# Spreading the experts' factors by transfers instead of by matmuls in a mixture-of-experts layer on Trainium2

## The chip, the cores and the metric

The kernel runs on one core of a Trainium2 chip. The metric is the device time of one execution in microseconds (us); lower is better. The engines are TensorE (PE in the profile; PEld is its weight load), VectorE (DVE), ScalarE (ACT), GpSimd (POOL) and SyncE (SP), whose queue issues most of the DMA transfers. Each engine works through its own list of instructions in order; they meet only through semaphores. SBUF is the working memory of 128 partitions, PSUM the eight banks (2 KB per partition each) that TensorE writes.

## The reference

Two layers with gates are computed on `x` (8 sequences, 128 tokens, width 256). The change touches only the last sublayer, a mixture of eight experts with top-2 routing and a shared expert:

```
logits = x @ gate_w.T;  probs = softmax(logits);  top_w, top_i = top_k(probs, 2)
combine = the two weights, divided by their sum, at the two experts (8 per token)
h = silu(x @ w_gate[e]) * (x @ w_up[e])            # hidden width 176 per expert
moe = sum over e of (h @ w_down[e]) * combine[e]
sh  = silu(x @ sw_gate) * (x @ sw_up)              # hidden width 704
out = x + tanh(g) * (moe + (sh @ sw_down) * sigmoid(x @ shared_gate_w))
```

Before it stand the convolution sublayer, a quantised dense sublayer and the cross attention.

## The kernel before

The hidden units of all experts and of the shared expert are laid side by side: 8 x 176 + 704 = 2112 units, cut into 17 chunks of 128 (`NCH`), the last one half full. A chunk holds one or two owners (expert 0 to 7, or 8 for the shared one). The 1024 tokens are two groups of 512. A *step* is one chunk with one token group, numbered n = 8 i + m: in round i the four chunks 4 i to 4 i + 3 run with the first token group (m = 0 to 3), then with the second (m = 4 to 7). So there are steps 0 to 31; the half chunk 16 is done for both groups at once as step 32.

In a step TensorE computes the products "gate" and "up" (`products`, 12 matmuls of 512 columns, since every operand is split into a high and a low part), and a third array of the same shape: the factor of each hidden unit and token, that is the routing weight of the unit's owner (`factors`, one matmul of a 0/1 selection matrix with the turned routing weights `CBT`). These take three of four PSUM banks (4 to 7) in turn. ScalarE applies SiLU to gate (`act_silu`), VectorE multiplies by up and then by the factor (`multiply_gates`), ScalarE rounds the result to its high part (`act_hi`), VectorE computes the low part (`low_hidden`), and TensorE adds 12 down matmuls of 256 columns (`down`) into the banks 0 to 3, which hold the output until the end. TensorE runs the products and factors of step n + 1 before the down matmuls of step n (`pe_chunks`).

The weights of a chunk arrive as 128 x 896 values (gate, up, down, selection matrix) in one of two buffers `WST` by `load_w` on SyncE; ScalarE rounds them to the high part (`split_w`, into four buffers `WHI`, one for each chunk of a round), GpSimd subtracts for the low part (`split_low`). `load_w(c)` waits until chunk c - 2 is split. The order on every engine is written out by hand or by loops over rounds.

The routing weights per token, `CB`, are turned by TensorE into bank 3 (`turn_weights`, one for each token group), from where VectorE takes a high and a low part into `CBT` (`split_weights`). Bank 3 is then used again: by `turn_x` in the first group, and by `clear(1)`, which opens the accumulation, in the second.

Of the kernel before, what the change touches and what calls it, by code (L numbers as in the profile page):

```python
# [10 lines left out]
B, TOK, L = 8, 128, 256  # L11
NH0, HD0 = 16, 8
NH1, HD1 = 16, 8
NE, EI, SI = 8, 176, 704
NI = NE * EI + SI
NCH = -(-NI // 128)
WCOLS = 2 * 128 + 2 * 128 + L + 128
# [9 lines left out]
def flamingo_program(nc, x, ctx, ctxT, mask, maskT, kpad, skip, gains, kern, biasq, wqkvT, bqk, bv,  # L27
# [5 lines left out]
    with stack:  # L33
# [3 lines left out]
        def sem(name):  # L37
            return stack.enter_context(nc.semaphore(name))
# [54 lines left out]
        def flat(t):  # L93
            return t.rearrange("p a b l -> p (a b l)")
# [37 lines left out]
        HLO = [flat(KS[r][:, :, :, :])[:, 1024:1536] for r in range(2)]  # L132
        CBT = [flat(QS[t][:, :, :, :])[:, 1536:2048] for t in range(2)]
        ZR = flat(KS[0][:, :, :, :])[:, 1536:2048]
        R1, R2 = (QF[:, c:c + 256].rearrange("p (b i j) -> p b i j", b=B // 2, i=NE) for c in (1536, 1792))
        rt = sb("rt", [128, 2, NE + 1])
        LG = sb("LG", [128, B, NE + 1])
# [11 lines left out]
        def scratch(name, shape):  # L149
            return nc.dram_tensor(name, shape, f32, kind="Internal").ap()  # L150
# [2 lines left out]
        ak_dram = scratch("ak_dram", [8, B, L])  # L153
        od_dram = scratch("od_dram", [B, 4, 2, 2, 16, L])
        rd_dram = scratch("rd_dram", [B, NH1, L])


        names = """ctx_in cr_in ct_in consts_in kern_in attn_in msk_in mask_in router_in
# [4 lines left out]
            s_ps s_used nm_done aux_ps q2_done e_ps p_done pv_done ov_done od_out rc_done rd_out  # L163
            side_done parts_done swap_done sums_done ready
            x3_done xt_ps xt_done xth_done xtl_done l_ps l_done l_exp cb_done
            cbt_ps cbt_done cbt_zero whi_done wlo_done
            guc_g guc_u guc_c sil_done t_done h_done hhi_done hlo_done down_half down_done y_done out_done""".split()
        S = {n: sem(n) for n in names}
        x_in = [sem(f"x_in{j}") for j in range(2)]
        T_in = [sem(f"T_in{j}") for j in range(4)]  # L170
        q_in = [sem(f"q_in{j}") for j in range(4)]
        w_in = [sem(f"w_in{j}") for j in range(2)]
        vn_in = [sem(f"vn_in{j}") for j in range(2)]
        dc_in = [sem(f"dc_in{j}") for j in range(2)]
        rd_in = [sem(f"rd_in{j}") for j in range(2)]
# [8 lines left out]
        def after(eng, ins, name, n):  # L184

            ins.then_inc(S[name], 1)
            eng.wait_ge(S[name], n)
# [10 lines left out]

        def turn_bank(use):
            return (4, 5, 7)[use % 3]  # L200

        def places(o):
            return o // 4, (o // 2) % 2, 2 * (o % 2)
# [25 lines left out]
        def _(sp):  # L229
# [56 lines left out]
            def load_w(c, r, first=False):  # L286

                if not first:
                    sp.wait_ge(S["whi_done"], c - 1)
                    sp.wait_ge(S["wlo_done"], c - 1)  # L290
                sp.dma_start(WST[r], wpack[ds(c, 1), :, :].rearrange("c p n -> (c p) n")).then_inc(w_in[r], 16)

            def regroup(b):

# [26 lines left out]
                if b > BD - 3:  # L321
                    load_w(b - BD + 4, b % 2)
            give_back(BD - 1)
            with sp.Fori(1, NCH // 4) as i:
                for r in range(4):
                    load_w(4 * i + r, r % 2)
            sp.wait_ge(S["whi_done"], NCH - 2)
            sp.wait_ge(S["wlo_done"], NCH - 2)
            for rows, cols in ((slice(0, 128), slice(0, 512)), (slice(0, 64), slice(512, 768)), (slice(64, 128), slice(512, 768)),
                               (slice(0, 128), slice(768, WCOLS))):  # L330
                src = slice(0, 64) if rows.start else rows
                sp.dma_start(WST[0][rows, cols], wpack[NCH - 1, src, cols]).then_inc(w_in[0], 16)
            for n, b in enumerate((0, 4, 2, 6)):
                sp.wait_ge(S["y_done"], 2 * n + 2)
                sp.dma_start(out[b:b + 2].rearrange("b p l -> p b l"), X[:, b:b + 2, :]).then_inc(S["out_done"], 16)
# [4 lines left out]
        def _(act):  # L340
# [139 lines left out]
            def turned_high(n, b):  # L480
                act.wait_ge(S["xt_done"], n)
                act.activation(XTH[:, :, b, :], XT[:, :, b, :], ACT.Copy).then_inc(S["xth_done"], 1)

            def split_w(i, r):

                act.wait_ge(w_in[r % 2], 16 * (2 * i + r // 2) + (64 if isinstance(i, int) and i == NCH // 4 else 16))
                if isinstance(i, int) and i == 0:
                    act.wait_ge(S["e_ps"], 8 * NO)
                    act.wait_ge(S["whi_done"], 3)
                else:  # L490
                    act.wait_ge(S["down_done"], 8 * i + r - 3)
                act.activation(WHI[r], WST[r % 2], ACT.Copy).then_inc(S["whi_done"], 1)  # L492

            def act_silu(i, m):

                n = 8 * i + m
                act.wait_ge(S["guc_g"], n + 1)
                need(act, "t_done", n - 1)
                act.activation(SIL[m % 2], PS[:, 4 + (3 * m) % 4, :], ACT.Silu).then_inc(S["sil_done"], 1)

            def act_hi(i, m):
                n = 8 * i + m
                act.wait_ge(S["h_done"], n + 1)
                need(act, "down_done", n - 1)
                act.activation(HHI[m % 2], HH[m % 2], ACT.Copy).then_inc(S["hhi_done"], 1)  # L505

            def act_chunks(i, first=False, last=False):
                for m in range(8):
                    if first and m == 0:
                        split_w(0, 3)  # L510
                    elif m < 2 and not first:
                        split_w(i, m + 2)
                    elif m == 6 or (m == 7 and not last):
                        split_w(i + 1, m - 6)
                    if first and m == 3:
                        router_exp(1)
                    act_silu(i, m)
                    if first and m in (1, 2):
                        turned_high(m + 1, slice(4, 7) if m == 1 else slice(7, 8))
                    act_hi(i, m)  # L520

            act_chunks(0, first=True)
# [188 lines left out]
        def _(dve):  # L711
# [311 lines left out]
            def multiply_gates(i, m):  # L1023

                n = 8 * i + m
                dve.wait_ge(S["sil_done"], n + 1)
                dve.wait_ge(S["guc_u"], n + 1)
                after(dve, dve.tensor_tensor(TU[m % 2], SIL[m % 2], PS[:, 4 + (3 * m + 1) % 4, :], ALU.mult), "t_done", n + 1)  # L1028
                dve.wait_ge(S["guc_c"], n + 1)
                need(dve, "hlo_done", n - 1)  # L1030
                dve.tensor_tensor(HH[m % 2], TU[m % 2], PS[:, 4 + (3 * m + 2) % 4, :], ALU.mult).then_inc(S["h_done"], 1)  # L1031

            def low_hidden(i, m):

# [50 lines left out]
        def _(pe):  # L1085
# [245 lines left out]
            def turn_x(parts, signal=True):  # L1331
                for k, b, dst in parts:
                    pe.wait_ge(S["xn_done"], 3 * B + b + 1)
                    last = pe.transpose(dst, XN[:, b, k * 128:(k + 1) * 128], ident[:, :])
                if signal:
                    last.then_inc(S["xt_ps"], 1)

            def place(c):
                return banks(2, 2)[:, c * 128:c * 128 + 128]
# [14 lines left out]
            def clear(t):  # L1354
                for n in range(2 * t, 2 * t + 2):
                    mm(PS[:, n, :], ZR[:, 0:128], ZR, start=True, stop=False, skip_group_check=True)

            def gate_up(i, m, t):
                products(i, m, t)
                factors(i, m, t)  # L1360

            def products(i, m, t):

                n, r = 8 * i + m, m % 4 if t == m // 4 else 0
                xh, xl = token_group(XTH, t), token_group(XTL, t)
                if t == 0:
                    pe.wait_ge(S["whi_done"], 4 * i + r + 1)
                    pe.wait_ge(S["wlo_done"], 4 * i + r + 1)
                for part, ready, count, signal in ((0, "h_done", n - 1, "guc_g"), (1, "sil_done", n, "guc_u")):
                    need(pe, ready, count)  # L1370
                    o = PS[:, 4 + (3 * m + part) % 4, :]
                    for k in range(2):
                        c = slice(256 * part + 128 * k, 256 * part + 128 * k + 128)
                        mm(o, WHI[r][:, c], xh[:, k, :, :], start=(k == 0), stop=False)  # L1374
                        mm(o, WHI[r][:, c], xl[:, k, :, :], start=False, stop=False)  # L1375
                        last = mm(o, WLO[r][:, c], xh[:, k, :, :], start=False, stop=(k == 1))  # L1376
                    last.then_inc(S[signal], 1)

            def factors(i, m, t):
                n, r = 8 * i + m, m % 4 if t == m // 4 else 0  # L1380
                need(pe, "t_done", n)
                mm(PS[:, 4 + (3 * m + 2) % 4, :], WHI[r][:, 768:896], CBT[t], start=True, stop=True).then_inc(S["guc_c"], 1)

            def down(i, m, t):
                n, r = 8 * i + m, m % 4 if t == m // 4 else 0
# [30 lines left out]
            products(0, 1, 0)  # L1416
            pe.wait_ge(S["cbt_done"], 2)
            factors(0, 0, 0)
            turn_x([(k, b, place(3 * k + b - 4)) for k in range(2) for b in range(4, 7)])
            factors(0, 1, 0)  # L1420
            down(0, 0, 0)
# [8 lines left out]
            products(0, 4, 1)  # L1430
            down(0, 3, 0)
            pe.wait_ge(S["cbt_done"], 4)
            clear(1)
            factors(0, 4, 1)
            for m in range(4, 8):
# [93 lines left out]
```

## Time and profile before

| | us |
|---|---|
| median of three runs | 390.4 (389.51 to 390.79) |
| profiled execution | 391.5 |
| its span | 389.7 |
| TensorE busy | 359.5 (92%) |
| VectorE busy | 280.5 (72%) |
| ScalarE busy | 171.1 (44%) |
| GpSimd busy | 145.5 (37%) |
| granted TensorE clock, mean | 0.966 |

The span is the time from the first to the last instruction in one profiled execution. Busy time of matmuls overlaps, so the busy share of TensorE alone does not say how close it is to its best; the starts in the timeline do. The expert part takes the last 160 us or so; steps 8 to 31 lie between about 270 and 376 us.

### The profile page before, as it was taken

Reading aid. Unit: us, or ns where it says so; the run is one execution under the profiler, and the core shown is the slowest. Engines: PE = TensorE matmul, PEld = TensorE weight load, DVE = VectorE, ACT = ScalarE, POOL = GpSimd, SP = SyncE. Lnnn points to the kernel's source line nnn. Section 1 sums busy time; section 2 is a strip of 40 time slices with the busy share of each in tenths; the row PEclk is TensorE's granted clock in tenths of the full one; section 3 lists DMA queues with packets and bytes.
Section 4 is the critical chain, followed back from the end, with each engine's and each line's share of the span. In section 5 each row is a group of like instructions: output and inputs, shape, how many; then the busy total and the mean of one; then the engine's idle time right before and its main releaser. Section 6 shows DMA issues by size and latency. Waiting matters only on the chain.

```text
span 389.7 us, 6580 instructions
## 1 busy us (share of the span) xinstructions
PE 359.5 (92%) x2410; PEld 248.4 (64%) x2414; DVE 280.5 (72%) x435; ACT 171.1 (44%) x308; POOL 145.5 (37%) x165
## 2 busy tenths in 40 slices
PE   6999999858579999999999977999999999999993
PEld 4644445624123666666765555888888888888863
DVE  4999998998876999999996686764454445444445
ACT  3500003654123598888887433534324522443320
POOL 1685896650222001266554964204201410330100
PEclk9899999978989999999998889999999999999998
DMA  7816223370046101111132210003300310120003
GB/s 272 267 40 189 48 74 94 128 286 0 1 164 217 41 8 37 46 58 58 45 103 82 62 41 6 2 0 98 95 2 12 126 50 0 50 93 0 2 0 108
DMA packets 21099, 29.27 MB, mean 75 GB/s; under 512 B 4424, under 2 KB 14160, under 8 KB 20944
## 3 DMA queue, kind: packets, MB, share of 16 engines
q1 hardware_dynamic: 20064, 28.37, 22.9%
q10 hardware_dynamic: 1008, 0.54, 0.5%
q8 instruction: 17, 0.28, 0.3%
q14 instruction: 10, 0.08, 0.1%
HBM read 19.76 MB, written 2.85 MB: 58 GB/s over the span
## 4 chain that ended last, share of the span: by engine, by line
PE 65%; DVE 18%; DMA 7%; POOL 4%; issue 3%; SPq 1%; ACT 1%; DVEq 0%; POOLq 0%
PE PS L1374 7%; PE PS L1375 7%; PE PS L1376 7%; PE PS L1278 5%; PE PS L1263 4%; PE PS L1393 4%; PE PS L1392 4%; PE PS L1391 4%; PE PS L1224 4%; PE PS L1174 3%; PE PS L1123 2%; PE PS L1124 2%; PE PS L1127 2%; DMA VA<-ctxT_in 2%; DVE negm L927 2%
## 5 line engine op out<-in xcount | busy, mean ns | idle before, releaser
L927 DVE TENSOR_REDUCE negm<-PS 128x4 f32<-128x1024 f32 x64 | 75.2, 1217 | 6.7 <-PE PS L1224 6.7
L651 POOL TENSOR_TENSOR KS<-C,QS 128x768 fp32r<-128x768 f32 x17 | 31.3, 1843 | 100.6 <-ACT QS L492 100.4
L505 ACT ACTIVATE QS<-osb 128x512 fp32r<-128x512 f32 x33 | 20.8, 631 | 79.0 <-DVE osb L1031 79.0
L1028 DVE TENSOR_TENSOR KVP<-KVP,PS 128x512 f32<-128x512 f32 x33 | 22.7, 688 | 44.8 <-PE PS L1376 42.2
L1374 PE MATMUL PS<-HI,QS 128*128 128x512 f32 x128 | 51.3, 401 | 0.5 <-DVE FX L943 0.5
L1375 PE MATMUL PS<-LO,QS 128*128 128x512 f32 x128 | 50.7, 396 | 0.0
L1376 PE MATMUL PS<-HI,KS 128*128 128x512 f32 x128 | 50.3, 393 | 0.0
L1391 PE MATMUL PS<-QS 128*128 128x256 f32 x128 | 36.3, 284 | 2.3 <-DVE KS L1038 2.3
L1038 DVE TENSOR_TENSOR KS<-osb,QS 128x512 fp32r<-128x512 f32 x33 | 22.8, 691 | 21.6 <-ACT QS L505 21.6
L440 ACT ACTIVATE KVP<-PS 128x512 f32<-128x512 f32 x64 | 34.1, 599 | 8.5 <-PE PS L1263 7.5
L1174 PE MATMUL PS<-kq,identb 128*128 128x512 bf16 x114 | 31.2, 417 | 5.6 <-DVE small L741 4.2
L1392 PE MATMUL PS<-KS,QS 128*128 128x256 f32 x128 | 36.2, 283 | 0.0
L1393 PE MATMUL PS<-QS,KS 128*128 128x256 f32 x128 | 36.2, 283 | 0.0
L1224 PE MATMUL PS<-KS,QS 32*128 32x256 f32 x256 | 34.9, 305 | 1.1 <-DVE negm L927 1.1
L1263 PE MATMUL PS<-Q,KS 32*128 32x256 f32 x256 | 34.8, 329 | 0.9 <-ACT KVP L440 0.7
L557 POOL TENSOR_TENSOR KVP<-VT,VA 128x1024 f32<-128x1024 f32 x15 | 31.1, 2077 | 8.4 <-PE PS L1127 8.3
L1263 PEld LDWEIGHTS PS<-Q,KS 32*128 32x128 f32 x256 | 22.8, 188 | 16.2 <-issue 7.3
L1224 PEld LDWEIGHTS PS<-KS,QS 32*128 32x128 f32 x256 | 25.2, 183 | 5.1 <-DVE negm L927 3.3
L1374 PEld LDWEIGHTS PS<-HI,QS 128*128 128x128 f32 x128 | 24.5, 192 | 5.6 <-DVE FX L943 0.9
L1376 PEld LDWEIGHTS PS<-HI,KS 128*128 128x128 f32 x128 | 24.4, 190 | 5.4
L1391 PEld LDWEIGHTS PS<-QS 128*128 128x128 f32 x128 | 24.4, 191 | 4.5 <-issue 3.4
L1375 PEld LDWEIGHTS PS<-LO,QS 128*128 128x128 f32 x128 | 24.6, 192 | 4.0
(213 smaller groups left out, 704.6 us busy)
## 6 DMA issues: line engine op xcount, KB each, us to landing
C<-wpack_in SPq DMA_DIRECT2D x16, 448.0 KB, 3.2
KS<-KVP SPq DMA_DIRECT2D x12, 256.0 KB, 2.7
T<-kpad_in SPq DMA_DIRECT2D x16, 128.0 KB, 3.1
QS<-HI SPq DMA_DIRECT2D x8, 256.0 KB, 2.7
od_dram<-T SPq DMA_DIRECT2D x12, 128.0 KB
X<-x_in SPq DMA_DIRECT2D x2, 512.0 KB, 5.2
VA<-ctxT_in SPq DMA_DIRECT2D x1, 1024.0 KB, 8.4
C<-ctx_in SPq DMA_DIRECT2D x1, 1024.0 KB, 7.0
```

What stands on the lines that cost most here:

```text
L440: act.activation(PR[o % 2][i], PS[:, turn_bank(use_of_score(o, i)), :], ACT.Exp).then_inc(S["p_done"], 1)
L651: pool.tensor_tensor(WLO[r], WST[r % 2][:, 0:768], WHI[r][:, 0:768].bitcast(f32), ALU.subtract).then_inc(S["wlo_done"], 1)
L927: dve.tensor_reduce(negm[:, o % 2, p // 2, g:g + 2, :], banks(g, 2).rearrange("p (g h s) -> p g h s", g=2, h=2), AX.X, ALU.max, negate=Tru ...
L1174: mm(PS[:, bank, :], identb[:, :], kq[:, :, :].rearrange("p k f -> p (k f)"), start=True, stop=True)
L1224: last = mm(PS[:, g, half * L:(half + 1) * L], QS[j][rows, a, b2, half * 128:(half + 1) * 128], KS[j][rows, a, b2, :], start=True, stop=True)
L1263: last = mm(PS[:, bank, k * L:(k + 1) * L], KS[j][rows, a0 + a, b2, k * 128:(k + 1) * 128], Q2[rows, o % 2, a, :], start=True, stop=True)
L1374: mm(o, WHI[r][:, c], xh[:, k, :, :], start=(k == 0), stop=False)
L1375: mm(o, WHI[r][:, c], xl[:, k, :, :], start=False, stop=False)
L1376: last = mm(o, WLO[r][:, c], xh[:, k, :, :], start=False, stop=(k == 1))
L1391: mm(o, HHI[m % 2][:, c], WHI[r][:, 512:768], start=False, stop=False, skip_group_check=True)
L1392: mm(o, HHI[m % 2][:, c], WLO[r][:, 512:768], start=False, stop=False, skip_group_check=True)
L1393: last = mm(o, HLO[m % 2][:, c], WHI[r][:, 512:768], start=False, stop=False, skip_group_check=True)
```

## The change

Steps 0 to 7 and the last half chunk (`joined(i)`) stay as they are. For steps 8 to 31:

- the factor matmul is left out, and the banks 4 to 7 go two to a step (`ring`);
- ScalarE copies the turned routing weights (9 rows of 512 tokens) of each token group from bank 3 to SBUF (`keep_weights`); SyncE writes both to a tensor in DRAM, `cb_dram`;
- for each step SyncE issues two DMAs (`load_factors`) that read one row of `cb_dram` each and repeat it over the partitions of one owner, into one of four buffers `FAC` (512 columns, 256 KB). A chunk with one owner is cut into two halves of 64. From step 12 on a load waits for the multiply of four steps before;
- VectorE multiplies by this buffer instead of by PSUM;
- weights of chunks 4 to 15 are loaded and split without the selection matrix (768 instead of 896 columns);
- TensorE waits for ScalarE's copies before it writes bank 3 again.

```diff
+        CBS = [flat(t[:, :, :, :])[0:NE + 1, 1536:2048] for t in (CT, OT)]
+        FAC = PRO[0:4]
...
+        cb_dram = scratch("cb_dram", [NE + 1, B * TOK])
...
+        def joined(i):
+
+            return isinstance(i, int) and i in (0, NCH // 4)
+
+        def ring(i, m, part):
+
+            return 4 + (3 * m + part if joined(i) else 2 * m + part) % 4
...
-                sp.dma_start(WST[r], wpack[ds(c, 1), :, :].rearrange("c p n -> (c p) n")).then_inc(w_in[r], 16)
+                cols = WCOLS if c < 4 else 768
+                sp.dma_start(WST[r][:, 0:cols], wpack[c, :, 0:cols]).then_inc(w_in[r], 16)
+
+            def load_factors(n):
+
+                c, t = 4 * (n // 8) + n % 4, (n // 4) % 2
+                rows = [128 * c + k for k in range(1, 128) if (128 * c + k) % EI == 0 and 128 * c + k <= NE * EI]
+                cut = rows[0] - 128 * c if rows else 64
+                need(sp, "h_done", n - 3 if n > 11 else 0)
+                for part, e in ((slice(0, cut), 128 * c // EI), (slice(cut, 128), (128 * c + cut) // EI)):
+                    src = cb_dram[min(e, NE), 512 * t:512 * t + 512]
+                    sp.dma_start(FAC[n % 4][part, :], src.partition_broadcast(part.stop - part.start)).then_inc(f_in[n % 4], 16)
...
-            with sp.Fori(1, NCH // 4) as i:
-                for r in range(4):
-                    load_w(4 * i + r, r % 2)
+            load_w(4, 0)
+            load_w(5, 1)
+            for t in range(2):
+                sp.wait_ge(S["cbs_done"], t + 1)
+                sp.dma_start(cb_dram[:, 512 * t:512 * t + 512], CBS[t]).then_inc(S["cb_out"], 16)
+            sp.wait_ge(S["cb_out"], 32)
+            for i in range(1, NCH // 4):
+                if i > 1:
+                    load_factors(8 * i - 4)
+                    load_w(4 * i, 0)
+                    load_factors(8 * i - 3)
+                    load_w(4 * i + 1, 1)
+                    load_factors(8 * i - 2)
+                    load_factors(8 * i - 1)
+                load_factors(8 * i)
+                load_factors(8 * i + 1)
+                load_factors(8 * i + 2)
+                load_w(4 * i + 2, 0)
+                load_factors(8 * i + 3)
+                load_w(4 * i + 3, 1)
+            load_factors(2 * NCH - 6)
...
+            for n in range(2 * NCH - 5, 2 * NCH - 2):
+                load_factors(n)
...
+            def keep_weights(t):
+                act.wait_ge(S["cbt_done"], 2 * t + 2)
+                act.activation(CBS[t], PS[0:NE + 1, 3, :], ACT.Copy).then_inc(S["cbs_done"], 1)
...
+                    if first and m in (0, 4):
+                        keep_weights(m // 4)
                     act_hi(i, m)
...
-                dve.wait_ge(S["guc_c"], n + 1)
+                if joined(i):
+                    dve.wait_ge(S["guc_c"], n + 1 if i == 0 else 9)
+                    factor = PS[:, ring(i, m, 2), :]
+                else:
+                    dve.wait_ge(f_in[m % 4], 64 * i - 32 + 32 * (m // 4))
+                    factor = FAC[m % 4]
                 need(dve, "hlo_done", n - 1)
-                dve.tensor_tensor(HH[m % 2], TU[m % 2], PS[:, 4 + (3 * m + 2) % 4, :], ALU.mult).then_inc(S["h_done"], 1)
+                dve.tensor_tensor(HH[m % 2], TU[m % 2], factor, ALU.mult).then_inc(S["h_done"], 1)
...
                 products(i, m, t)
-                factors(i, m, t)
+                if joined(i):
+                    factors(i, m, t)
```

On TensorE, the end of step 8's products and the first down matmuls of step 7, before (a row is line, operation, output <- inputs, size, and the semaphores it waits for; line numbers after the change are those of the changed kernel; `QS` holds the high weights and `KS` the low ones, `HI` and `LO` the parts of x):

```order
L1374 MATMUL PS<-HI,QS 128x512
L1375 MATMUL PS<-LO,QS 128x512
L1376 MATMUL PS<-HI,KS 128x512
L1382 MATMUL PS<-QS 128x512 [waits t_done]
L1391 MATMUL PS<-QS 128x256 [waits hlo_done,hhi_done]
L1392 MATMUL PS<-KS,QS 128x256
L1393 MATMUL PS<-QS,KS 128x256
```

The same place after the change:

```order
L1430 MATMUL PS<-HI,QS 128x512
L1431 MATMUL PS<-LO,QS 128x512
L1432 MATMUL PS<-HI,KS 128x512
L1447 MATMUL PS<-QS 128x256 [waits hlo_done,hhi_done]
L1448 MATMUL PS<-KS,QS 128x256
L1449 MATMUL PS<-QS,KS 128x256
```

The matmul of line 1382, with its wait for the multiply by up (`t_done`), is gone between the products and the down matmuls; the same holds in steps 9 to 31.

On SyncE, the loads of weights from chunk 4 on, before, the first half of a loop over rounds (`C` holds the two buffers `WST`):

```order
L324 UNCONDITIONAL_BRANCH
L324 ISA
L291 ISA [waits wlo_done,whi_done]
L291 DMA C<-wpack_in 128x896
L291 ISA [waits wlo_done,whi_done]
L291 DMA C<-wpack_in 128x896
```

After the change, a stretch of the second round, from the factors of step 17 (two rows) to the weights of chunk 11 (`KVP` holds the buffers `FAC`):

```order
L314 DMA KVP<-cb_dram 80x512 [waits h_done]
L314 DMA KVP<-cb_dram 48x512
L314 DMA KVP<-cb_dram 64x512 [waits h_done]
L314 DMA KVP<-cb_dram 64x512
L304 DMA C<-wpack_in 128x768 [waits wlo_done,whi_done]
L314 DMA KVP<-cb_dram 64x512 [waits h_done]
L314 DMA KVP<-cb_dram 64x512
L304 DMA C<-wpack_in 128x768 [waits wlo_done,whi_done]
```

Each load of weights, here of chunks 10 and 11, stands behind the two DMAs of one step's factors, which wait for `h_done`, VectorE's multiply.

On TensorE, around the factor matmuls of the steps 0 and 1, before (`XN` is the normalised x, turned into bank 3 among others):

```order
L1376 MATMUL PS<-HI,KS 128x512
L1382 MATMUL PS<-QS 128x512 [waits cbt_done]
L1334 MATMUL PS<-ident,XN 128x128 [waits xn_done] x6
L1382 MATMUL PS<-QS 128x512 [waits t_done]
L1391 MATMUL PS<-QS 128x256 [waits hlo_done,hhi_done]
```

And after:

```order
L1432 MATMUL PS<-HI,KS 128x512
L1438 MATMUL PS<-QS 128x512 [waits cbt_done]
L1389 MATMUL PS<-ident,XN 128x128 [waits xn_done,cbs_done]
L1389 MATMUL PS<-ident,XN 128x128 [waits xn_done] x5
L1438 MATMUL PS<-QS 128x512 [waits t_done]
L1447 MATMUL PS<-QS 128x256 [waits hlo_done,hhi_done]
```

The first of the six transposes now also waits for ScalarE's first copy (`cbs_done`).

## Rows read from the trace of the kernel before

**Rows 1.** Windows: microseconds, busy us of each engine (instructions), granted clock, DMA share, GB/s.
```profile
core 0: us, PE busy (x) PEld busy (x) DVE busy (x) ACT busy (x) POOL busy (x), PEclk, DMA share, GB/s
262.00:376.00 114.00, 114.00 (x648) 100.18 (x647) 53.75 (x78) 42.32 (x66) 24.03 (x13) 1.00 0.15 45
```

**Rows 2.** Waits of TensorE from 262 us to the end: total, times, longest.
```profile
PE PS L1470 <- DVE KS L1038: 0.7, 1, 0.7
```

**Rows 3.** Timeline of TensorE, steps 8, 15, 31: start, duration, line, operation, tiles.
```profile
272.91 0.39 PE L1382 MATMUL PS<-QS 128*128 128x512 f32 x1
...
303.76 0.39 PE L1382 MATMUL PS<-QS 128*128 128x512 f32 x1
303.98 0.28 PE L1391 MATMUL PS<-QS 128*128 128x256 f32 x1
...
308.39 0.28 PE L1391 MATMUL PS<-QS 128*128 128x256 f32 x1
...
374.26 0.39 PE L1382 MATMUL PS<-QS 128*128 128x512 f32 x1
```

**Rows 4.** Timeline of VectorE, ScalarE and GpSimd around step 15.
```profile
304.03 0.69 DVE L1028 TENSOR_TENSOR KVP<-KVP,PS 128x512 f32<-128x512 f32 x1 [1.60 <-PE PS L1376]
304.75 0.69 DVE L1031 TENSOR_TENSOR osb<-KVP,PS 128x512 f32<-128x512 f32 x1
306.13 0.69 DVE L1038 TENSOR_TENSOR KS<-osb,QS 128x512 fp32r<-128x512 f32 x1 [0.70 <-ACT QS L505]
...
302.60 0.60 ACT L499 ACTIVATE KVP<-PS 128x512 f32<-128x512 f32 x1
306.01 0.94 ACT L492 ACTIVATE QS<-C 128x896 fp32r<-128x896 f32 x1
...
298.21 1.85 POOL L651 TENSOR_TENSOR KS<-C,QS 128x768 fp32r<-128x768 f32 x1 [20.10 <-ACT QS L492]
302.62 1.86 POOL L651 TENSOR_TENSOR KS<-C,QS 128x768 fp32r<-128x768 f32 x1 [2.56 <-ACT QS L492]
```

**Rows 5.** Timeline of VectorE and GpSimd at 215 to 220 us.
```profile
215.30 1.21 DVE L980 COPY VT<-PS 128x1024 f32<-128x1024 f32 x1
218.29 1.62 DVE L1048 TENSOR_TENSOR LO<-VT,HI 128x1024 fp32r<-128x1024 f32 x1
...
213.38 0.73 POOL L643 TENSOR_TENSOR CT<-CT,MB 128x256 f32<-128x256 f32 x1
218.91 1.58 POOL L643 TENSOR_TENSOR OT<-OT,MB 128x256 f32<-128x256 f32 x1
```

**Rows 6.** SyncE's queue: an issue, issue durations (min/median/max), a wait.
```profile
300.28 9.14 SPq L291 DMA_DIRECT2D C<-wpack_in  x3
...
L312 SPq DMA_DIRECT2D CT<-rd_dram x3: 565/570/580, 164.2 to 210.0; - x3
...
SPq L312 <- DMA rd_dram<-rc: 9.5, 6, 2.2
```

**Rows 7.** DMA issues (KB each, us to landing), and landings of line 291.
```profile
MB<-mask_in SPq DMA_DIRECT2D x1, 1024.0 KB, 7.1
CT<-rd_dram SPq DMA_DIRECT2D x3, 128.0 KB, 2.5
...
DMA to landing us min/median/max: 3.0/3.2/4.7
```

**Rows 8.** Timeline of VectorE, TensorE and ScalarE in the first eight steps.
```profile
231.04 0.68 DVE L1017 TENSOR_TENSOR QS<-PS,QS 9x512 fp32r<-9x512 f32 x1
254.53 0.68 DVE L1017 TENSOR_TENSOR QS<-PS,QS 9x512 fp32r<-9x512 f32 x1
...
235.04 0.82 PE L1334 MATMUL PS<-ident,XN 128*128 128x128 f32 x6
256.26 0.63 PE L1356 MATMUL PS<-KS 128*128 128x512 f32 x2
...
236.03 0.63 ACT L505 ACTIVATE QS<-osb 128x512 fp32r<-128x512 f32 x1 [7.01 <-DVE osb L1031]
```

More of the change, by code:

```diff
@@ L165, in flamingo_program @@
             x3_done xt_ps xt_done xth_done xtl_done l_ps l_done l_exp cb_done
-            cbt_ps cbt_done cbt_zero whi_done wlo_done
+            cbt_ps cbt_done cbt_zero cbs_done cb_out whi_done wlo_done
             guc_g guc_u guc_c sil_done t_done h_done hhi_done hlo_done down_half down_done y_done out_done""".split()
@@ L172, in flamingo_program @@
         w_in = [sem(f"w_in{j}") for j in range(2)]
+        f_in = [sem(f"f_in{j}") for j in range(4)]
         vn_in = [sem(f"vn_in{j}") for j in range(2)]
@@ L491, in split_w @@
                     act.wait_ge(S["down_done"], 8 * i + r - 3)
-                act.activation(WHI[r], WST[r % 2], ACT.Copy).then_inc(S["whi_done"], 1)
+                cols = WCOLS if isinstance(i, int) and i == 0 else 768
+                act.activation(WHI[r][:, 0:cols], WST[r % 2][:, 0:cols], ACT.Copy).then_inc(S["whi_done"], 1)
+            def keep_weights(t):
+                act.wait_ge(S["cbt_done"], 2 * t + 2)
+                act.activation(CBS[t], PS[0:NE + 1, 3, :], ACT.Copy).then_inc(S["cbs_done"], 1)
             def act_silu(i, m):
@@ L498, in act_silu @@
                 need(act, "t_done", n - 1)
-                act.activation(SIL[m % 2], PS[:, 4 + (3 * m) % 4, :], ACT.Silu).then_inc(S["sil_done"], 1)
+                act.activation(SIL[m % 2], PS[:, ring(i, m, 0), :], ACT.Silu).then_inc(S["sil_done"], 1)
             def act_hi(i, m):
@@ L1027, in multiply_gates @@
                 dve.wait_ge(S["guc_u"], n + 1)
-                after(dve, dve.tensor_tensor(TU[m % 2], SIL[m % 2], PS[:, 4 + (3 * m + 1) % 4, :], ALU.mult), "t_done", n + 1)
-                dve.wait_ge(S["guc_c"], n + 1)
+                after(dve, dve.tensor_tensor(TU[m % 2], SIL[m % 2], PS[:, ring(i, m, 1), :], ALU.mult), "t_done", n + 1)
+                if joined(i):
[4 more added lines that the diff above has]
+                    factor = FAC[m % 4]
                 need(dve, "hlo_done", n - 1)
-                dve.tensor_tensor(HH[m % 2], TU[m % 2], PS[:, 4 + (3 * m + 2) % 4, :], ALU.mult).then_inc(S["h_done"], 1)
+                dve.tensor_tensor(HH[m % 2], TU[m % 2], factor, ALU.mult).then_inc(S["h_done"], 1)
             def low_hidden(i, m):
@@ L1370, in products @@
                     need(pe, ready, count)
-                    o = PS[:, 4 + (3 * m + part) % 4, :]
+                    o = PS[:, ring(i, m, part), :]
                     for k in range(2):
@@ L1381, in factors @@
                 need(pe, "t_done", n)
-                mm(PS[:, 4 + (3 * m + 2) % 4, :], WHI[r][:, 768:896], CBT[t], start=True, stop=True).then_inc(S["guc_c"], 1)
+                mm(PS[:, ring(i, m, 2), :], WHI[r][:, 768:896], CBT[t], start=True, stop=True).then_inc(S["guc_c"], 1)
             def down(i, m, t):
@@ L1418, in _ @@
             factors(0, 0, 0)
+            pe.wait_ge(S["cbs_done"], 1)
             turn_x([(k, b, place(3 * k + b - 4)) for k in range(2) for b in range(4, 7)])
@@ L1432, in _ @@
             pe.wait_ge(S["cbt_done"], 4)
+            pe.wait_ge(S["cbs_done"], 2)
             clear(1)
```

## The prediction

> **What bounds the kernel now.** I read the windows first, because the page's shares mix stages with different limits. From 262 to 376 us, the expert part, TensorE is busy 114.00 of 114.00 us at a granted clock of 1.00 (the 2.4 GHz level), while VectorE has 53.75, ScalarE 42.32 and GpSimd 24.03, and the DMA engines a share of 0.15 [rows 1]. Then the waits of TensorE from 262 us to the end: there is one, 0.7 us in the last half chunk [rows 2]. So in this stretch the end moves exactly as the sum of TensorE's instructions moves, as long as no other engine becomes late.
>
> Third, TensorE's timeline shows what the sum is made of [rows 3]. The durations shown (0.39 and 0.28 us) overlap and must not be added; what counts is the distance between starts. The factor matmul L1382 of step 15 starts at 303.76 and the next instruction at 303.98: it takes 0.22 us of the stream. From step 8's factor matmul (272.91) to step 31's (374.26) are 23 steps: 101.35 / 23 = 4.41 us each.
>
> Last, the other engines over step 15 [rows 4], to see how much room they have. Its products are all issued when L1382 starts (303.76). VectorE multiplies SiLU by up at 304.03 and by the factor at 304.75; ScalarE rounds in between; VectorE's low part starts at 306.13 and ends at 306.82. TensorE's first down matmul that needs it starts at 308.39 [rows 3]: 1.57 us of slack.
>
> **The change part by part.**
>
> *Removed matmuls.* In steps 8 to 31 the factor matmul goes: 24 instructions, the first and the last of them in [rows 3]. Each is worth its distance in the stream, 0.22 us by the rounded starts and at most 0.23. I take 0.225: 24 x 0.225 = 5.4 us (5.3 to 5.5), all on the path, since the stream has no gap [rows 2]. The step becomes 4.41 - 0.225 = 4.18 us.
>
> *What is late next.* Between the products of a step and its down matmuls stood two factor matmuls, its own and the next step's. Both go, so the slack of the chain through VectorE and ScalarE falls from 1.57 to 1.57 - 0.45 = 1.12 us. The chain keeps its length if the multiply costs the same with the factor in SBUF as in PSUM: the low part L1038 has both inputs in SBUF and takes 0.69 us, as L1031 with one in PSUM does [rows 4]. Cost 0. Two banks per step instead of three free no wait that the trace shows, so they bring no gain.
>
> *Where SBUF is shared.* The multiply now reads two SBUF tensors. At 218 us such an instruction of VectorE (L1048, 1024 columns) ran beside GpSimd's L643: VectorE took 1.62 us, where a 1024-column copy took 1.21, and GpSimd 1.58 instead of 0.73 [rows 5]. So a meeting costs either engine 0.4 to 0.85 us. Do they meet? GpSimd's split L651 ends at 302.62 + 1.86 = 304.48, the multiply starts at 304.75: 0.27 us apart [rows 4]. After the change ScalarE's split, which releases GpSimd's, handles 768 of 896 columns, 0.94 x 128 / 896 = 0.13 us less, and the step is 0.225 shorter: 0.27 + 0.13 - 0.225 = 0.17 us apart. Not met; a meeting at the edges would be held inside the 1.12 us. Cost 0; the far end is among the rivals.
> The Trainium skill (SBUF — State Buffer, section "Who interferes with whom") says that a VectorE instruction with two SBUF inputs contends with a GpSimd instruction that reads SBUF, and that the later of the two is blocked fully until the first is done. By that rule the change makes 24 instructions of VectorE vulnerable that were not before. The trace at 218 us agrees that GpSimd is held.
>
> *Factor transfers.* Two DMAs per step, 256 KB together, 24 x 256 KB = 6.3 MB in about 100 us: 63 GB/s beside the 45 of now, which take a share of 0.15 [rows 1], so about 0.36 by estimate. An issue on SP takes 0.57 us [rows 6], two 1.14 us of a 4.18 us step. Nearest rows for the landing: a broadcast of 128 KB from DRAM, 2.5 us, and the broadcast mask of 1024 KB, 7.1 us [rows 7]. The load for step n waits for the multiply of step n-4 and is needed by that of step n: 4 x 4.18 - 0.69 = 16.0 us, less 1.4 for waking and issuing, leaves 14.6 us for a landing of 2.5 to 7.1. Hidden.
> The first load: VectorE has split the turned weights at 254.53 + 0.68 = 255.21 [rows 8]; ScalarE copies them to SBUF until 255.8 (0.60, as its SiLU of the same width [rows 4]); the store is issued by 256.4 and its write waited for 2.2 us, the longest of its kind [rows 6]: 258.6; two issues, 259.8; landing 262.3 to 266.9. Step 8's multiply comes after 272.91 [rows 3]. Hidden by 6 us at least.
>
> *The two copies on ScalarE, and TensorE's waits for them.* The first runs at 231.72 to 232.3 in ScalarE's idle 7.01 us, and the transposes that now wait for it start at 235.04 [rows 8]: 2.7 us of cover. The second ends at 255.8, and the clearing matmul that now waits for it starts at 256.26 [rows 8]: 0.4 us of cover, the thinnest here. Cost 0; without cover one copy, 0.6 us.
>
> *The weight loads behind the factors.* Here a queue gets longer on SP. In the second and third round of four chunks, the load of the third chunk stands behind the factors that wait for the multiply two steps ahead of the round, and the load of the fourth behind the next ones. Before, the load of chunk 10 was issued at 300.28, 0.22 us after GpSimd's split of chunk 8 had ended at 300.06 [rows 4, 6]. Now: that multiply (step 14's) ends at 304.75 - 4.41 + 0.69 = 301.03, and + 0.22 + 1.14 gives 302.39. ScalarE splits chunk 10 at 306.01, after the change 305.78 on the same scale [rows 4]. That leaves 3.39 us for a landing that took 3.0 / 3.2 / 4.7 us (minimum, median, maximum) with 448 KB [rows 7]; it is 384 KB now, with 256 KB of factors just ahead. On the edge. A late split first eats the slack of the SiLU behind it, which ends at 303.20 for a multiply at 304.03 [rows 4]: 0.83 - 0.225 + 0.13 = 0.73 us; then the 1.12 us of the chain. TensorE stalls only by what the landing exceeds 3.39 + 0.73 + 1.12 = 5.24 us, four times in the kernel (chunks 10, 11, 14 and 15). From the row's 4.7 us the cost is 0, from the far row's 7.1 us 4 x 1.86 = 7.4 us. I take 0: 448 KB from the same tensor is the nearest row by far.
>
> **The sum.** -5.4 us, and nothing against it. The profiled execution took 391.5 us (span 389.7, 1.8 around it); after, 386.1 (span 384.3). The median of the runs is 390.4, 1.1 below that execution, so the median becomes 385.0.
>
> **Rivals.**
> - *The weight loads of chunks 10, 11, 14 and 15 stall TensorE.* For it: the factors go directly ahead in the same queue. Against it: 4.7 us was the slowest of sixteen. With landings of 5.7 us it costs 4 x 0.46 = 1.8 us, time 386.8. It turns the sign by more than 0.3% from a landing of 5.24 + (5.4 + 1.2) / 4 = 6.9 us; at 7.1 us the time is 392.4, slower than before.
> - *VectorE's multiply is held by GpSimd.* In 11 of the 24 steps GpSimd has a split (chunks 6 to 16). If each multiply came just behind the start of a split and waited for all of it, TensorE would stall 1.86 - 1.12 = 0.74 us each time, 8.1 us: 393.1, slower. Against it: GpSimd is first by 2 us and about to end. This is what the rule makes of the worst alignment.
> - *The transfers don't keep pace*, and every step waits for its factor. This needs a landing above 14.6 us; with 20 us, each round of four steps would lose 5.4 less the chain's 1.12, 4.3 us, six times 25.7: 410.7. No row is near.
> - *The place is not given back*, because the chain through VectorE and ScalarE takes over: it would have to be 1.12 + 0.225 = 1.35 us longer per step to eat all: 390.4, no change. Nothing in the rows lengthens it so.
>
> **Chances.** Forecast 0.87 (own range 384.2 to 386.2: the three runs lie between 389.51 and 390.79, and a copy or two may cost some tenths); weight loads late but the kernel still faster 0.04 (386.2 to 388.5), late enough to be slower 0.02; GpSimd 0.02; pace 0.01; nothing gained 0.04. A measurement can tell about 1.2 us (0.3%) from no change. Faster 0.91, same 0.04, slower 0.05. The range reaches up to 386.9 for the milder late loads, and down to 384.1.
>
> **What would show it.** Right: TensorE's step at 4.18 us from step 8 on, no wait of TensorE before the last half chunk, VectorE's multiply by the factor at 0.69 us right behind the one by up. Wrong: an idle time of TensorE ahead of a down matmul that VectorE's low part ends, in steps 16, 17, 24 and 25 (late weights) or in all steps with a split (held multiply); an idle time of VectorE ahead of the multiply that a DMA ends (pace); a granted clock below 1.00 in that stretch.

## The result, and the profile after

The changed kernel takes 386.24 us (median of 20 runs) where the kernel before took 391.62 beside it; ratio 0.9877, 95% interval 0.9857 to 0.9897. That is 4.8 us less (4.0 to 5.6). The ratio leaves out the few executions that ran in a slower state of the chip with a lower clock; the two medians, over all 20, differ by 5.4. The forecast was 385.0, or 5.4 less. Both medians lie 1.2 us above the values of the forecast (391.62 for 390.4, 386.24 for 385.0): what agrees is the difference, not the time itself. A profiled execution took 385.06 us, with a span of 383.2.

The expert part of the changed kernel, as a window (before: [rows 1]), and the waits of TensorE from 262 us to the end (before: [rows 2]):

```profile
262.00:370.00 108.00, 108.00 (x622) 95.07 (x622) 53.40 (x77) 39.72 (x64) 23.87 (x13) 1.00 0.32 93
```
```profile
PE PS L1528 <- DVE KS L1093: 0.7, 1, 0.7
```
TensorE is still busy without a gap at a granted clock of 1.00, and its only wait is again the one in the last half chunk. The DMA engines went from a share of 0.15 to 0.32 and from 45 to 93 GB/s, and no instruction of TensorE waits for it.

TensorE's timeline at step 15 (before: [rows 3]; line 1432 is the last matmul of the products, line 1447 the first of the down matmuls), with VectorE's, ScalarE's and GpSimd's over steps 15 to 17 below it (before: [rows 4]); line 1078 is VectorE's multiply by up, 1086 the one by the factor, 1093 the low part, 536 ScalarE's split of weights, 701 GpSimd's:

```profile
300.92 0.39 PE L1432 MATMUL PS<-HI,KS 128*128 128x512 f32 x1
301.15 0.28 PE L1447 MATMUL PS<-QS 128*128 128x256 f32 x1
...
305.10 0.39 PE L1432 MATMUL PS<-HI,KS 128*128 128x512 f32 x1
305.33 0.28 PE L1447 MATMUL PS<-QS 128*128 128x256 f32 x1
```
```profile
301.42 0.69 DVE L1078 TENSOR_TENSOR KVP<-KVP,PS 128x512 f32<-128x512 f32 x1 [1.38 <-PE PS L1432]
302.14 0.69 DVE L1086 TENSOR_TENSOR osb<-KVP 128x512 f32<-128x512 f32 x1
303.53 0.69 DVE L1093 TENSOR_TENSOR KS<-osb,QS 128x512 fp32r<-128x512 f32 x1 [0.70 <-ACT QS L553]
...
306.51 0.69 DVE L1086 TENSOR_TENSOR osb<-KVP 128x512 f32<-128x512 f32 x1 [0.23 <-DVE KVP L1078]
...
310.50 0.96 DVE L1086 TENSOR_TENSOR osb<-KVP 128x512 f32<-128x512 f32 x1
...
303.54 0.85 ACT L536 ACTIVATE QS<-C 128x768 fp32r<-128x768 f32 x1
308.13 0.85 ACT L536 ACTIVATE QS<-C 128x768 fp32r<-128x768 f32 x1 [0.26 <-DMA C<-wpack_in]
...
304.46 1.85 POOL L701 TENSOR_TENSOR KS<-C,QS 128x768 fp32r<-128x768 f32 x1 [2.49 <-ACT QS L536]
309.06 1.85 POOL L701 TENSOR_TENSOR KS<-C,QS 128x768 fp32r<-128x768 f32 x1 [2.74 <-ACT QS L536]
```
The down matmuls follow the products directly, and the step is 305.33 - 301.15 = 4.18 us. VectorE's low part of step 15 ends at 303.53 + 0.69 = 304.22 for a down matmul at 305.33: 1.11 us of slack where 1.12 was worked out. Two small things happen that the forecast had called edges. In step 17 ScalarE waits 0.26 us for the weights of chunk 11. GpSimd's split then begins later and meets the multiply, which takes 0.96 instead of 0.69 us. A third was not foreseen. In step 16 the multiply by the factor starts 0.23 us after the one before it has ended, where elsewhere it is 0.03, so 0.20 us late: in the first step of each round, and only there, the trace has a register instruction of line 1083 between the two. All of it stays inside the slack.

The queue of SyncE (before: [rows 6]), the landings of the weights (line 304) and of the factors (line 314), in us (before, of the weights: [rows 7]):

```profile
298.68 1.09 SPq L314 DMA_DIRECT2D KVP<-cb_dram  x2
299.87 0.53 SPq L304 DMA_DIRECT2D C<-wpack_in  x1
302.86 1.08 SPq L314 DMA_DIRECT2D KVP<-cb_dram  x2
304.04 0.53 SPq L304 DMA_DIRECT2D C<-wpack_in  x1
```
```profile
DMA to landing us min/median/max: 2.9/3.6/4.4
```
```profile
DMA to landing us min/median/max: 1.7/2.9/3.8
```
Two issues of factors take 1.1 us, as forecast, and each load of weights follows behind them.

VectorE's multiply by up starts once in every step. In step 8, in step 31 and in the last half chunk, before (line 1028) and after (line 1078):

```profile
273.18 0.69 DVE L1028 TENSOR_TENSOR KVP<-KVP,PS 128x512 f32<-128x512 f32 x1 [1.61 <-PE PS L1376]
374.53 0.69 DVE L1028 TENSOR_TENSOR KVP<-KVP,PS 128x512 f32<-128x512 f32 x1 [1.61 <-PE PS L1376]
379.78 0.69 DVE L1028 TENSOR_TENSOR KVP<-KVP,PS 128x512 f32<-128x512 f32 x1 [2.45 <-PE PS L1451]
```
```profile
272.16 0.69 DVE L1078 TENSOR_TENSOR KVP<-KVP,PS 128x512 f32<-128x512 f32 x1 [1.61 <-PE PS L1432]
368.30 0.69 DVE L1078 TENSOR_TENSOR KVP<-KVP,PS 128x512 f32<-128x512 f32 x1 [1.38 <-PE PS L1432]
373.32 0.69 DVE L1078 TENSOR_TENSOR KVP<-KVP,PS 128x512 f32<-128x512 f32 x1 [2.22 <-PE PS L1509]
```
From step 8 to the half chunk that is 106.60 us before and 101.16 after, 5.44 us less for the 24 places. The span fell by more, by 389.7 - 383.2 = 6.5 us. Of this, 273.18 - 272.16 = 1.02 us lie ahead of the first changed step. Most of that comes from where TensorE's clock fell, here in the windows from 231 to 234 and from 238 to 241 us, of before and of after:

```profile
231.00:234.00 3.00, 3.00 (x9) 2.31 (x8) 1.37 (x3) 0.00 (x0) 0.28 (x1) 0.55 0.46 148
238.00:241.00 3.00, 2.65 (x17) 2.48 (x18) 2.90 (x6) 1.30 (x2) 2.27 (x3) 1.00 0.00 0
```
```profile
231.00:234.00 3.00, 3.00 (x19) 2.50 (x17) 1.58 (x3) 0.59 (x1) 0.09 (x1) 1.00 0.48 137
238.00:241.00 3.00, 3.00 (x10) 2.44 (x9) 2.13 (x6) 0.92 (x2) 1.93 (x3) 0.50 0.00 0
```
Both executions have a stretch at the 1.2 GHz level. In the kernel before it comes early, and the multiply by up of step 1 starts 1.66 us later than in the changed kernel (239.10 against 237.44). In the changed kernel it comes some 7 us later and takes 0.63 us of that lead back by step 2. Why the clock falls in one place or the other is not shown. This part of the program is nearly the same in both, and over the seven runs below step 8 starts anywhere from 271.4 to 273.3 us, without order. One pair of profiles therefore overstates the gain; the 24 steps and the ratio of many runs agree.

### The profile page after: what moved, and what is told of

Same layout as the page of the kernel before. It is cut to its first block, busy times and chain, and to the rows that moved or that the text cites. A ratio compares the mean times of both kernels' runs of the same rounds, so it can differ in the third digit from the quotient of the medians.

```text
span 383.2 us, 6550 instructions
## 1 busy us (share of the span) xinstructions
PE 353.5 (92%) x2386; PEld 244.8 (64%) x2390; DVE 281.2 (73%) x435; ACT 170.5 (44%) x310; POOL 145.4 (38%) x165
## 4 chain that ended last, share of the span: by engine, by line
PE 65%; DVE 21%; DMA 5%; POOL 4%; issue 3%; ACT 2%; SPq 1%; DVEq 0%; POOLq 0%
PE PS L1430 8%; PE PS L1431 8%; PE PS L1432 7%; PE PS L1333 5%; PE PS L1318 5%; PE PS L1447 4%; PE PS L1449 4%; PE PS L1448 4%; PE PS L1279 4%; PE PS L1178 3%; PE PS L1182 2%; PE PS L1179 2%; DVE negm L977 2%; DVE bst L767 2%; PE PS L1229 2%
## 5 line engine op out<-in xcount | busy, mean ns | idle before, releaser
L1229 PE MATMUL PS<-kq,identb 128*128 128x512 bf16 x114 | 30.0, 405 | 5.6 <-DVE small L791 4.3
```

What stands on the lines that cost most here:

```text
L1229: mm(PS[:, bank, :], identb[:, :], kq[:, :, :].rearrange("p k f -> p (k f)"), start=True, stop=True)
```

## The experiments

**The reference again.** The changed kernel itself, beside the next three.

> The changed kernel itself, as the reference for the other three on the same chip. Ratio to before 0.9877 as in the first measurement (0.9857 to 0.9897); TensorE's step 4.18 us from step 8 on.

Measured: 385.74 against 391.16 us, ratio 0.9848 (0.9799 to 0.9897); VectorE's multiplies of steps 8 to 31 are 4.18 us apart.

**Transfers without the gain.** All transfers stay, but TensorE computes the factors too.

```diff
-            return 4 + (3 * m + part if joined(i) else 2 * m + part) % 4
+            return 4 + (3 * m + part) % 4
...
-                cols = WCOLS if c < 4 else 768
+                cols = WCOLS
...
                 products(i, m, t)
-                if joined(i):
-                    factors(i, m, t)
+                factors(i, m, t)
```

> Transfers as in the changed kernel, but the factor matmul of steps 8 to 31 still runs into a third bank that nobody reads (three banks in turn, 896 columns of weights as before). Theory (the gain is the 24 places in TensorE's stream, the transfers are hidden): step 4.41 us, time of before, ratio 0.997 to 1.003. Rival (transfers or the second SBUF input cost something that the removed matmuls overpay): slower than before, ratio above 1.003.

Measured: 391.1 us, ratio 0.9993 (0.9960 to 1.0025); the step is 4.41 us throughout, and from step 8 to the half chunk it is 106.60 us, as before the change. The theory holds: putting back 24 matmuls that nobody reads takes away the whole gain, and the transfers cost nothing that shows. The rival falls.

**The gain without transfers.**

```diff
             def load_factors(n):
 
+                if n > 11:
+                    return
...
-                    dve.wait_ge(f_in[m % 4], 64 * i - 32 + 32 * (m // 4))
+                    dve.wait_ge(f_in[m % 4], 32)
```

> The changed kernel without the factor transfers of steps 12 to 31: these multiply by the four buffers of steps 8 to 11, so the routing weights are not the right ones. Theory: time of the changed kernel within 0.2%, step 4.18 us. Rival (the measured gain of 1.23% is below the 1.39% of the sum because transfers cost 0.6 us): faster than the changed kernel by 0.6 us, ratio 0.986.

Measured: 385.41 us, ratio 0.9831 (0.9782 to 0.9880), beside 0.9848 with transfers; its steps are 4.18 us too, and TensorE has the same single wait. In the timing the two can't be told apart, and the intervals are too wide to exclude a difference of 0.6 us. The trace excludes it: a stream without gaps, with the same step, has no place where a transfer could cost time (101.16 us from step 8 to the half chunk, as with transfers).

**Only the matmul gone.** Three banks in turn and 896 columns of weights, as before (the first two edits shown for the second experiment, with ScalarE's split to match, without the third).

> The changed kernel with the side edits undone: three banks in turn (the third unused) and 896 columns of weights loaded and split. Theory: time of the changed kernel within 0.2%, step 4.18 us. Rival (two banks per step or shorter weights bring part of the gain): slower than the changed kernel by 1 us or more.

Measured: 384.67 us, ratio 0.9840 (0.9795 to 0.9885), step 4.18 us. The two-bank turn and the shorter weights bring nothing to the time. They only shorten ScalarE's split, about 0.84 instead of 0.94 us.

**Weights later.**

```diff
-                load_w(4 * i + 2, 0)
                 load_factors(8 * i + 3)
+                load_w(4 * i + 2, 0)
                 load_w(4 * i + 3, 1)
```

> The changed kernel with SyncE's load of a round's third chunk of weights moved behind one more step's factors, so about 4.2 us later. Theory (1.84 us of slack between a late split of weights and TensorE): the load of chunk 10 is issued near 304.0 instead of 299.87, lands 3.6 us later, ScalarE's split comes 4.2 us late; TensorE stalls 4.2 - 1.84 = 2.4 us, in step 16 and again in step 24, 4.8 us in all, about 391 us, ratio to before 0.996 to 1.002. Rival (weights have a step or more of cover, since the chunk's own products are two steps away): no stall, ratio 0.984 to 0.989.

Measured: 394.02 us, ratio 1.0074 (1.0033 to 1.0115): slower than before. The direction is the theory's, the size is not: against the 0.9877 of the changed kernel some 7.7 us (0.0197 of 391) instead of 4.8. ScalarE, VectorE and TensorE in step 16:

```profile
308.98 0.84 ACT L536 ACTIVATE QS<-C 128x768 fp32r<-128x768 f32 x1 [4.81 <-DMA C<-wpack_in]
...
310.34 0.69 DVE L1078 TENSOR_TENSOR KVP<-KVP,PS 128x512 f32<-128x512 f32 x1 [5.45 <-ACT KVP L547]
311.26 1.03 DVE L1086 TENSOR_TENSOR osb<-KVP 128x512 f32<-128x512 f32 x1 [0.23 <-DVE KVP L1078]
...
310.36 0.50 PE L1430 MATMUL PS<-HI,QS 128*128 128x512 f32 x1 [1.38 <-ACT KVP L547]
...
313.82 0.35 PE L1447 MATMUL PS<-QS 128*128 128x256 f32 x1 [1.79 <-DVE KS L1093]
```
Three things were mis-sized. The load was issued at 304.72 and the split that waited for it began at 308.98, 4.3 us later and not 3.6; undelayed it would have begun at 304.08, 0.54 us after the rounding ahead of it, so it was 4.9 us late. The slack at this place is not 1.84 us: the register at the start of the round takes 0.20, and the multiply, which now meets GpSimd's split, takes 0.34 more; that leaves 1.30. TensorE's stream then lost 1.64 us waiting for the SiLU (two starts are 0.23 us apart without a wait, here 1.76 and then 0.34) and 2.03 us for the low part, 3.67 in all (4.9 - 1.30 = 3.60), and nearly the same in step 24. And in step 17 the clock fell after these waits:

```profile
314.00:316.00 2.00, 2.00 (x14) 1.90 (x14) 1.77 (x2) 0.17 (x1) 1.61 (x1) 0.77 0.95 238
316.00:318.00 2.00, 2.00 (x6) 1.56 (x5) 0.85 (x2) 0.63 (x1) 0.00 (x0) 0.50 0.43 149
318.00:320.00 2.00, 2.00 (x11) 1.65 (x10) 0.09 (x1) 0.60 (x1) 0.00 (x0) 0.87 0.78 228
```
From 315.1 to 318.5 TensorE ran at its 1.2 GHz level, with starts 0.43 us apart instead of 0.23, which cost another 1.6 us. After the waits of step 24 the granted clock stayed at 1.00. Twice 3.7 and 1.6 make up the 9.0 us by which this trace is longer than the changed kernel's from step 8 to the half chunk (110.14 against 101.16).

**GpSimd's split beside the multiply.**

```diff
                 for r in range(4):
+                    pool.wait_ge(S["guc_u"], 8 * i + r - 1)
+                    pool.tensor_tensor(MB[:, 2 + r, 0:128], MB[:, 0, 0:128], MB[:, 1, 0:128], ALU.mult)
                     split_low(4 * i + r, r)
...
-                load_factors(8 * i + 2)
                 load_w(4 * i + 2, 0)
-                load_factors(8 * i + 3)
+                load_factors(8 * i + 2)
                 load_w(4 * i + 3, 1)
+                load_factors(8 * i + 3)
```

> The changed kernel, but GpSimd begins each of its splits (chunks 4 to 15) with a small extra multiply, 128 columns, that waits for the products, so that the 1.85 us of the split start about 0.2 us before VectorE's multiply by the factor and run beside it; the weights of the third and fourth chunk are loaded ahead of the factors so that nothing else is late. Steps 6 and 7 (factor still in PSUM) are the comparison. Theory (a meeting costs some tenths, inside the 1.12 us of slack): the multiply takes 0.69 us in steps 6 and 7 and up to 1.7 us in steps 8, 9, 14 to 17 and 22 to 25, TensorE's step stays 4.18 us, ratio to before 0.984 to 0.989. Rival (the later instruction is blocked fully until the split ends): the multiply ends 1.6 us late, TensorE stalls about 0.5 us in each of the ten steps, 5 us in all, ratio 0.997 to 1.002.

Measured: 388.44 us, ratio 0.9938 (0.9903 to 0.9973), between the two. VectorE's multiply by the factor (line 1088) and GpSimd's split in steps 7, 8 and 9, and TensorE after step 8's products:

```profile
268.52 0.69 DVE L1088 TENSOR_TENSOR osb<-KVP,PS 128x512 f32<-128x512 f32 x1
...
273.12 1.87 DVE L1088 TENSOR_TENSOR osb<-KVP 128x512 f32<-128x512 f32 x1 [0.23 <-DVE KVP L1080]
...
277.63 1.54 DVE L1088 TENSOR_TENSOR osb<-KVP 128x512 f32<-128x512 f32 x1
...
268.20 1.85 POOL L701 TENSOR_TENSOR KS<-C,QS 128x768 fp32r<-128x768 f32 x1
272.60 1.84 POOL L701 TENSOR_TENSOR KS<-C,QS 128x768 fp32r<-128x768 f32 x1
276.77 1.85 POOL L701 TENSOR_TENSOR KS<-C,QS 128x768 fp32r<-128x768 f32 x1
...
276.53 0.36 PE L1449 MATMUL PS<-QS 128*128 128x256 f32 x1 [0.25 <-DVE KS L1095]
```
With one input in PSUM (step 7) the multiply takes 0.69 us in the middle of a split. With both in SBUF it ends 0.55 us after the split, wherever it began: 274.99 after 274.44, 279.17 after 278.62. GpSimd, which came first, loses nothing. So the meeting costs what is left of the split, as the rival has it, and not some tenths. The time came out between the two because 1.0 to 1.5 us of the split were left when the multiply began, not 1.6, which made it 0.9 to 1.4 us longer, and the slack took most of it: in five of the ten steps nothing reached TensorE, in the other five its stream lost 0.48 us each, 2.4 us in all.

**Further than the change.** Factors by transfer also in steps 6 and 7 and in the last half chunk, with three banks in turn.

```diff
-        def joined(i):
+        def joined(i, m):
 
-            return isinstance(i, int) and i in (0, NCH // 4)
+            return isinstance(i, int) and i == 0 and m < 6
...
+                if i == 1:
+                    load_factors(6)
+                    load_factors(7)
...
+            sp.wait_ge(S["h_done"], 2 * NCH - 5)
+            for t in range(2):
+                sp.dma_start(FAC[0][64 * t:64 * t + 64, :], cb_dram[NE, 512 * t:512 * t + 512].partition_broadcast(64)).then_inc(f_in[0], 16)
...
```

> The changed kernel carried further: factors by transfer from step 6 on instead of step 8, and for the last half chunk too; three banks in turn. Theory: two more places of 0.225 us, and 0.1 us of the last half chunk's chain, 0.55 us below the changed kernel; TensorE's steps 4.18 us apart from step 6 on; ratio to before 0.983 to 0.988, not to be told from the changed kernel by its time alone. Rival (the transfers come too early for the buffers or the queue, and VectorE waits for the first of them): an idle time of VectorE before its multiply in step 6 or 7, no gain.

Measured: 385.75 us, ratio 0.9859 (0.9824 to 0.9894); it beats the kernel before, but can't be told from the changed kernel by time. In the trace the steps are 4.18 us apart from step 6 on, VectorE waits for no transfer, and from step 8 to the end it takes 110.94 us, against 111.04. The theory's parts are there, 0.55 us in sum; that the whole is faster than the changed kernel is not shown.

## Why the prediction was right, point by point

- *Removed matmuls, 24 x 0.225 us.* Right. 23 steps went from 101.35 to 96.14 us, the last distance from 5.25 to 5.02: 5.44 us. The kept matmul of the second experiment shows that nothing else pays.
- *The chain through VectorE and ScalarE.* Right: 1.11 us of slack left, the multiply 0.69 us from SBUF as from PSUM.
- *Where SBUF is shared.* The placing was right (the two mostly miss each other), the price was wrong. I read [rows 5] as 0.4 to 0.85 us per meeting; the runs show that the later instruction waits for the end of the earlier. Read so, these rows say the same: L643 started at 218.91 and ended at 220.49, 0.58 us after L1048 had ended. L1048's own 1.62 us fit too, with GpSimd's row just ahead of that one:

```profile
217.66 1.18 POOL L642 TENSOR_TENSOR OT<-OT 128x256 f32<-128x256 f32 x1
```
This instruction ended at 218.84, 0.55 us after L1048 had started, and L1048 ended 1.07 us later. By the sum this had no weight, since the meetings that did occur, 0.27 us in step 17, lay in the slack.
- *Factor transfers.* Right: landing 1.7 to 3.8 us for up to 14.6 us of cover, no wait of VectorE.
- *The two copies.* Right: the second ended at 254.22 + 0.59 = 254.81 and TensorE's clear started at 255.24, 0.43 us later, where 0.4 was worked out.
- *The weight loads behind the factors.* Right that they are on the edge (one split waited 0.26 us) and cost nothing, but my 5.24 us for a harmless landing was too generous. The slack behind a late split is 1.3 us instead of 1.84 at the start of a round, so by the same sum TensorE would stall from about 4.7 us. The four loads in question (chunks 10 and 11, then 14 and 15) landed in:

```profile
DMA to landing us min/median/max: 3.6/3.8/4.1
DMA to landing us min/median/max: 3.5/3.5/3.6
```
The slowest landing of all, 4.4 us, belongs to the load of chunk 8, which is not split until 16 us later. So the margin was 0.6 us rather than 1.1. The 4.7 us of [rows 7] that the forecast took as the slowest was likewise another load, chunk 2's at 197.84 us.
- *The sum.* 5.4 us lies inside the 4.0 to 5.6 that 20 runs give, and the steps of the traces give 5.44. That no term came against it is in part luck: two of the costs set to 0, the meeting and the late load, had the wrong price, and the slack was wide enough for both.

## What to carry to other kernels

Where one engine's stream has no gaps, price a removed instruction by the distance between starts, and then spend the effort on what becomes late next. Write down the slack of each follower in a chain together, not one by one: a late split, a register set at a loop's start and a shared port all draw on the same microsecond. When something is moved behind other transfers in a queue, compare its landing with the slack again, because a margin of some tenths looks like no cost at all until it is gone.

## What the runs showed of the hardware that was not expected

VectorE's multiply of 512 columns with both inputs in SBUF, started while GpSimd's split of 768 columns runs, ends 0.55 us after the split's end; with one input in PSUM it isn't touched (0.69 us). This agrees with the Trainium skill (SBUF — State Buffer, "Who interferes with whom"), by which the later of the two is blocked fully, where I had taken it for a share.

In the run with later weights, waits that cost TensorE's stream 1.6 and 2.0 us, with six matmuls between them, were followed by 3.4 us at the 1.2 GHz level in one round (granted clock 0.50 from 316 to 318 us), and by none in the next, where it stayed at 1.00. That the waits caused it is not shown.
